# Waiting for landed chunks once in four steps in a four-layer graph network kernel

## The edit

Where each step of `EdgePass` masked its count out of the register word and waited for that many landed chunks, now the first of every four steps does this for the count of the last of the four, and the other three don't wait for it; the last four steps wait each by itself. In the unweighted passes the wait for the one-hot matrices, which are finished four at a time, is also left to the first of the four. ScalarE's `turn_about` in layer 3's pass waits in the same way. The counts rise with the step.

```diff
+LANDED_AT_ONCE = 4
...
             def step(self, e, i):
                 if i % GROUP == 0:
                     load_slots(e, "tensor", i)
-                needed = chunks_needed(e, "tensor", i)
+                alone = i >= RANKED - LANDED_AT_ONCE
+                if alone or i % LANDED_AT_ONCE == 0:
+                    e.wait_ge(self.landed.sem, chunks_needed(e, "tensor", i if alone else i + LANDED_AT_ONCE - 1))
                 rows = slot_rows(e, "tensor", i, 0, FEAT)
                 if self.weighted:
                     e.wait_ge(*self.hot(i))
-                else:
+                elif i % 4 == 0:
                     e.wait_ge(*self.hot4(i // 4))
                 if i >= len(self.banks):
                     e.wait_ge(*self.added(i - len(self.banks)))
-                e.wait_ge(self.landed.sem, needed)
                 e.matmul(self.bank(i), ring_hots[:, i % HOTS, :], rows,
                          start=True, stop=True).then_inc(*self.product.up)
...
                 if i % GROUP == 0:
                     load_slots(e, "scalar", i)
-                needed = chunks_needed(e, "scalar", i)
+                alone = i >= STEPS_PAD - LANDED_AT_ONCE
+                if alone or i % LANDED_AT_ONCE == 0:
+                    e.wait_ge(s_landed[3].sem, chunks_needed(e, "scalar", i if alone else i + LANDED_AT_ONCE - 1))
                 row = slot_rows(e, "scalar", i, SIDE3, ROW3)
-                e.wait_ge(s_landed[3].sem, needed)
                 if i >= 4:
                     e.wait_ge(*mixed3(i - 4))
                 e.mul(reverse[:, i % 4, :], row, attr1[:, i:i + 1]).then_inc(*reversed3.up)
```

## The computation

```python
edge_index = jnp.stack([src, dst])
x = _layernorm(x + _L0_gnn_ref(x, edge_index, ...))                # attention, 8 heads
x = _layernorm(x + _L1_gnn_ref(x, edge_index, W1, ..., W2, ...))   # two graph convolutions
x = _layernorm(x + _L2_gnn_ref(x, edge_weight, W, b, src, dst))    # weighted sum over edges
x = _layernorm(x + _L3_gnn_ref(x, edge_index, edge_attr_2, ...))   # directed attention, 4 heads

# each convolution of L1:
msg = h[src] * norm[:, None]
return jax.ops.segment_sum(msg, dst, num_segments=n) + b
# L2:
msg = hw[src] * sym_norm[:, None]
agg = jax.ops.segment_sum(msg, dst, num_segments=n_nodes)
# L3:
messages = h_fwd[src] * direction[:, 0:1] + h_rev[src] * direction[:, 1:2]
```

## The kernel as it stood

| | before |
|---|---|
| time, median of 3 | 6590.07 us |
| the profiled execution's own time | 6584.1 us |
| its span | 6582.3 us |
| TensorE busy | 4227.4 us (64%) |
| VectorE busy | 3474.9 us (53%) |
| ScalarE busy | 2559.1 us (39%) |
| GpSimd busy | 3845.7 us (58%) |
| granted TensorE clock, mean | 0.733 of full speed |

### One profiled run, no edit

How to read it: one execution, slowest core, us unless ns; L and a number is a source line. 1 busy time by engine, 2 the same in 40 slices (tenths; PEclk the granted TensorE clock), 3 DMA queues, 4 the chain that set the end, 5 groups by cost and what they waited for, 6 DMA issues and landing times. The chain is left out here.

```text
span 6582.3 us, 86660 instructions
## 1 busy us (share of the span) xinstructions
PE 4227.4 (64%) x13357; PEld 2719.7 (41%) x13357; DVE 3474.9 (53%) x10780; ACT 2559.1 (39%) x6941; POOL 3845.7 (58%) x3995
## 2 busy tenths in 40 slices
PE   5877878886776777655565655555556446656564
PEld 3655656653433444433333333333333223333332
DVE  4666666675343344433333334445444446666668
ACT  2555555554444444434444442000000135555555
POOL 3555555554666666366666664666666465656552
PEclk7777777778888888877777777676776656666666
DMA  5333333332333333243333332333333111111111
GB/s 148 85 97 96 93 96 93 97 98 83 94 92 92 95 93 94 60 129 95 96 96 95 96 92 65 94 93 93 92 93 93 51 46 45 46 45 46 45 44 43
DMA packets 252627, 549.14 MB, mean 83 GB/s; under 512 B 71467, under 2 KB 136235, under 8 KB 252108
## 3 DMA queue, kind: packets, MB, share of 16 engines
q0 software_dynamic: 178752, 478.34, 26.5%
q1 hardware_dynamic: 66972, 58.64, 2.8%
q10 hardware_dynamic: 6384, 6.62, 0.4%
HBM read 501.16 MB, written 42.15 MB: 83 GB/s over the span
## 5 line engine op out<-in xcount | busy, mean ns | idle before, releaser
L1468 PE MATMUL bank<-scratch 128*128 x4986 | 1895.2, 513 | 1065.7 <-issue 804.3
L1478 DVE TENSOR_TENSOR reg_acc<-reg_acc,bank 128x256 f32 x2493 | 1046.5, 420 | 2080.5 <-PE bank L1468 1021.4
L1413 POOL DMA_INDIRECT scratch<-tab_x,src_idx x1566 | 1493.7, 954 | 937.2 <-issue 355.1
L1468 PEld LDWEIGHTS bank<-scratch 128*128 128x128 f32 x4986 | 1087.8, 247 | 1773.3 <-issue 1657.8
L1030 POOL DMA_INDIRECT reg_x<-tab_h,src_idx x832 | 813.6, 978 | 623.7 <-PE bank L1311 319.5
L1878 POOL DMA_INDIRECT scratch<-tab_h,src_idx x783 | 741.0, 946 | 535.1 <-SPq L1890 292.3
L1413 POOL DMA_INDIRECT scratch<-tab_h,src_idx x783 | 745.1, 952 | 487.1 <-issue 185.5
L1931 PE MATMUL bank<-reg_w,scratch 128*128 128x260 f32 x1664 | 715.6, 583 | 447.2 <-issue 408.9
L1437 ACT ACTIVATE scratch<-iota_row,dst_loc 128x128 f32<-128x128 f32 x1662 | 573.7, 392 | 516.7 <-PE bank L1468 290.0
L1931 PEld LDWEIGHTS bank<-reg_w,scratch 128*128 128x128 f32 x1664 | 420.0, 281 | 698.9 <-issue 574.8
L1311 PE MATMUL bank<-reg_x,scratch 128*128 128x265 f32 x1664 | 660.7, 515 | 58.9 <-DVE reg_x L1353 34.5
(11 more groups left out here) (314 smaller groups left out, 4350.5 us busy)
## 6 DMA issues: line engine op xcount, KB each, us to landing
scratch<-tab_x,src_idx POOLq DMA_INDIRECT x1566
scratch<-tab_h,src_idx POOLq DMA_INDIRECT x1566
reg_x<-tab_h,src_idx POOLq DMA_INDIRECT x832
tab_h<-scratch ACTq DMA_DIRECT2D x7, 924.0 KB, 4.2
reg_x<-in_x SPq DMA_DIRECT2D x7, 896.0 KB, 12.9
reg_w<-in_x SPq DMA_DIRECT2D x49, 128.0 KB
tab_x<-reg_acc SPq DMA_DIRECT2D x49, 128.0 KB
tab_xs<-reg_w SPq DMA_DIRECT2D x49, 128.0 KB
```

The source lines that it names most:

```text
L1413: e.indirect_dma_start(ring_rows[:, j % SLOTS, :], None, self.table, bass.IndirectOffsetOnAxis(ap=src_idx[:, j:j + 1], axis=0)).then_inc(* ...
L1468: e.matmul(self.bank(i), ring_hots[:, i % HOTS, :], rows, start=True, stop=True).then_inc(*self.product.up)
L1478: e.tensor_tensor(v, v, self.bank(i), ALU.add).then_inc(*self.added.up)
```

## Measured

Faster: a run takes 0.55% less time than it did.

The changed kernel takes 6548.0 us, the kernel before 6579.73 us (medians of 28 runs each). The ratio is 0.9945, with a 95% interval of 0.9932 to 0.9957: 36 us faster by the ratio (32 by the medians), where 180 us were forecast. The time lies in the range, but the gain is a fifth of what was expected.

A forecast was written before the change was run, and what follows sets the result against it. TensorE was taken to set the three passes' pace, with gathers capping the gain. Of 310 to 640 us removed, 120 to 260 were exposed, taken as 180, the last pass as nothing: 6590 - 180 = 6410 us, range 6240 to 6570.

The forecast's parts named there:

- The three passes run at TensorE's pace: Three passes at line 1468: TensorE sets the pace of 1.46 us a step, 804 us idle behind its own sequencer.
- Four tenths of the removed 310 to 640 us are exposed: TensorE's sequencer in the three passes: the rest runs behind matmuls, so 120 to 260 us are gained, taken as 180.
- The removed register work, 270 us at 144 ns in three steps of four: TensorE's sequencer, three passes: 1870 steps lose the mask (32 ns) and the bounds and move (112 ns), 270 us.
- The gathers cap the gain only in some stretches: GpSimd, three passes: 2349 gathers at 1.25 us need 2940 of 3650 us; stretches they pace gain nothing.
- The wait for three further chunks costs little: Three passes: the gathers' lead of 12 steps and more covers the three further chunks in most places.
- The rival of 6780 us: Three passes: farther waits cost up to 3.75 us each, nothing in "issue" gained, 190 us slower; slower by over 1%: 0.09.
- The last pass's saving on ScalarE counts as nothing: Last pass, line 1931: TensorE and VectorE pace it, ScalarE's saving is off the path, 0 to 20 us.

## Looking back

### Why the prediction was wrong

Main cause of the measured outcome: TensorE's sequencer is almost entirely off the path. The change took 1860 of 2493 masks away and half of the separate waits, and cut TensorE's idle time behind its own sequencer from 804 to 514 us. But the time it waits for VectorE to free a bank rose from 88 to 326 us, and the kernel gained only 36 us.

- **The three passes run at TensorE's pace: wrong.** This was read from TensorE's large "issue" idle and from VectorE's waits for it. With VectorE adding and TensorE multiplying only half of the columns, both engines were busy 333 and 457 us less, and the time was 0.1% under that of the changed kernel (ratios 0.9935 and 0.9945, inside each other's intervals). Who is waited for is not who sets the pace.
- **Four tenths of the removed 310 to 640 us are exposed: this is the step of the sum that failed.** With the change in the three passes alone the ratio was 0.997, about 20 us, so under a tenth of that sum was exposed. A kernel with the new farther waits and the old sequencer work took 1.001 times before's time, so the saving of both parts together, against that kernel, is 35 to 42 us.
- **The removed register work, 270 us at 144 ns in three steps of four: too large by its own measure.** The 112 ns row of these 144 also held the shift and bounds of the slot's place, which every step keeps: the changed kernel shows them by themselves, 2493 times with a median of 92 ns, and the count's own move has 29 ns. By the medians, the step's register rows on TensorE's sequencer come to 451 us before and 373 after, 79 us less. (Their recorded durations fell by 299 us, from 747 to 448, as single rows last up to 1.4 us; what fills those is not shown.) With 79 for 270 the sum is about 120 to 450 us and four tenths of it 50 to 180, still far above 20: the exposed share is the larger error.
- **The gathers cap the gain only in some stretches: too mild.** When every second gather behind the first 60 was left out in the three passes and all else kept, the kernel took 5391 us for 6582, and the second pass 774 us for 1178. In the changed kernel the 56 steps behind the last gather of that pass took 0.86 us each, those before 1.46. With all gathers in place, neither this change nor, on top of it, 457 us less of TensorE's matmuls brought the time more than 0.7% under that of the kernel before.
- **The gathers' pace is not the whole reason why the sequencer was hidden.** With the gathers thinned, the change was worth about as much as before, 26 to 36 us (medians of 5427 and 5391 us; the intervals allow from nothing to some 56 us). TensorE's issue time fell there from 253 to 119 us and its waits for VectorE rose from 68 to 180 us. That a sequencer's work stays hidden because the next stop is a full set of banks fits these waits, but was not tested by more banks.
- **The wait for three further chunks costs little: right.** Put on by itself it cost 0.1%, and no more than 0.25%. TensorE's waits for landed chunks fell from 131 to 91 us with the change. The rival of 6780 us is ruled out.
- **The last pass's saving on ScalarE counts as nothing: perhaps low by about 16 us,** by the difference between the whole change and its part in the three passes (0.9945 and 0.997, whose intervals touch); it was not run alone.

What stays open is how the gathers hold the steps. TensorE hardly waits for a landed chunk (91 us), and a gather waits only for a product at least 12 steps before its own, so no wait in the program explains the pace. What the traces do show is that with gathers running the engines get a product's semaphore count late. Adds that begin over 0.5 us after both the record of their product and the add before them are late by 1662 us in sum in the changed kernel's three passes, and by 418 us with half of the gathers. That is 1244 us less, where the passes together were 1151 us shorter. So these stops are large enough to be the whole effect, though nothing was run that changes them alone. Whether their cause is GpSimd's own work, the traffic of the transfers or their semaphores was not separated, since leaving a gather out takes away all three.

### What to carry to other kernels

"Issue" idle on the engine that others wait for is an upper bound of what leaner sequencer code can give, not an estimate: ask first at which wait the engine would stop next, here a bank two or four steps behind. Before trimming an engine, look for a stretch of the same loop in which one participant has finished (here the steps behind the last gather): its pace tells who fills the loop. A run with half the work of one engine tells the same. And before a register row is priced as saved, look at what else it computes: a fused row can hold work that stays, and only the changed kernel's rows show how much.

### What the runs showed of the hardware

While gathers run, products become visible long after TensorE's records of them end. The changed kernel's second pass, near its last gathers (start us, length, engine, line, what, count [idle before, releaser]):

```profile
3912.58 1.99 PE L1470 MATMUL bank<-scratch 128*128 x8 [0.86 <-SPq L1429]
...
3915.34 0.42 DVE L1480 TENSOR_TENSOR reg_acc<-reg_acc,bank 128x256 f32 x1 [1.88 <-PE bank L1470]
3915.44 0.95 POOL L1414 DMA_INDIRECT scratch<-tab_h,src_idx  x1 [0.30 <-PE bank L1470]
...
3916.69 0.95 POOL L1414 DMA_INDIRECT scratch<-tab_h,src_idx  x1 [0.30 <-issue]
3917.94 0.95 POOL L1414 DMA_INDIRECT scratch<-tab_h,src_idx  x1 [0.31 <-issue]
3919.60 0.42 DVE L1480 TENSOR_TENSOR reg_acc<-reg_acc,bank 128x256 f32 x1 [3.44 <-remote]
3919.72 0.95 POOL L1414 DMA_INDIRECT scratch<-tab_h,src_idx  x1 [0.83 <-remote]
...
3922.45 0.42 DVE L1480 TENSOR_TENSOR reg_acc<-reg_acc,bank 128x256 f32 x1 [2.10 <-PE bank L1470]
```

The eight matmuls are steps 768 to 771, recorded as done at 3914.57 us; the adds shown are those of steps 768, 769 and 770. VectorE was idle and waited only for the product, and GpSimd, which waits for the product of step 769 as well, got it 0.1 us after VectorE did. The trace has adds that begin over 0.5 us after both their product's record and the add before them ended; these delays sum to 453, 581 and 628 us in the three passes, and only 4 us of the second pass's 581 fall later than 2 us behind its last gather. With half of the gathers they sum to 153, 115 and 150 us, and with half of the columns to 447, 689 and 755 us. So they go with the gathers and not with the matmuls' size. The Trainium skill, Perfetto Trace Analysis, section "Summary: the profiler window per engine type", says that TensorE's window closes at an estimated end and that the propagation of the semaphore is outside it; the trace agrees: the record of step 769's product ends at about 3913.7 us, over 5 us before the add that it releases.

The trace also has records of the counts themselves. That of step 768 rose at 3915.21 us and that of step 769 at 3919.47, each 0.13 us before its add; the next four came at 3922.32, 3922.38, 3922.43 and 3922.47. Matmuls of neighbouring steps never start less than 0.43 us apart, so these four counts, 0.04 to 0.06 us apart, were held up and came in a burst; the adds did not start late by themselves. Of the 566 counts recorded in this pass while gathers ran, 169 follow another by less than 0.2 us, and of the 57 behind the last gather none. What holds them up is not shown.

The granted clock was 0.72 of full speed in the stretch with gathers and 0.94 in the 47 us behind the last one, where TensorE was busy 77% of the time and not 57%.
